# Axial attention in a wavelet kernel on eight cores: scratch image turned, output products split around the weight transposes, tail reordered

**Profile.** The page is one execution under the profiler, slowest core; times in us unless marked ns, Lnnn a source line. Parts: engine busy times, 40 slices in busy tenths (PEclk is TensorE's granted clock), DMA queues, the critical chain, the costliest instruction groups (busy, mean ns, idle before and its releaser), DMA issues.

```text
span 305.9 us, 13609 instructions; the slowest of 8 cores (300.8 to 305.9 us)
## 1 busy us (share of the span) xinstructions
PE 259.8 (85%) x5736; PEld 224.6 (73%) x5736; DVE 241.1 (79%) x477; ACT 182.1 (60%) x375; POOL 155.2 (51%) x242
## 2 busy tenths in 40 slices
PE   0896699999699899999999999996698797979964
PEld 0785677868578688888887878896587686857963
DVE  2898998799999967776787986785568788895875
ACT  3843576767467676656668686665656576545212
POOL 5365256555435564454464567675637456326400
PEclk9999999999979999999999999999979899986999
DMA  7970000700000000001012221222122301121113
GB/s 150 225 91 2 4 4 18 142 19 21 19 3 19 12 13 19 21 19 23 14 29 36 42 51 28 48 51 44 29 62 37 53 13 36 28 58 25 30 32 139
DMA packets 36952, 13.09 MB, mean 43 GB/s; under 512 B 32571, under 2 KB 34619, under 8 KB 36892
## 3 DMA queue, kind: packets, MB, share of 16 engines
q1 hardware_dynamic: 36892, 12.22, 20.2%
HBM read 6.71 MB, written 4.19 MB: 36 GB/s over the span
## 4 chain that ended last, share of the span: by engine, by line
PE 63%; ACT 11%; DVE 11%; issue 9%; DMA 3%; POOL 1%; SPq 1%; ACTq 0%; POOLq 0%; DVEq 0%
PE ps_pair L1148 16%; PE ps_out L1234 14%; PE ps_score L1177 14%; ACT prob_t L926 10%; PE ps_score L1193 9%; PE ps_pair L1221 5%; PE ps_pair L1132 3%; DVE row_max L728 2%; DMA x_rows<-in_x 2%; DVE prob L738 1%; DVE high L660 1%; DVE row_sums L841 1%; DVE high L687 1%; DVE mixed_fine L668 1%; DMA x_rows<-fine_out 1%
## 5 line engine op out<-in xcount | busy, mean ns | idle before, releaser
L926 ACT ACTIVATE prob_t<-ps_score 128x512 f32<-128x512 f32 x84 | 46.5, 595 | 54.8 <-PE ps_score L1193 54.8
L728 DVE TENSOR_REDUCE row_max<-ps_score 128x16 f32<-128x1024 f32 (+1 forms) x48 | 52.3, 1090 | 32.6 <-PE ps_score L1177 32.4
L1177 PEld LDWEIGHTS ps_score<-z_t,q_t 32*64 32x64 f32 x3072 | 39.5, 133 | 34.6 <-issue 32.5
L1177 PE MATMUL ps_score<-z_t,q_t 32*64 32x64 f32 (+1 forms) x3072 | 45.6, 231 | 18.0 <-ACT prob_t L926 9.7
L1148 PE MATMUL ps_pair<-z_t,w_score 128*128 128x128 f32 x384 | 58.2, 296 | 1.8 <-issue 1.1
L1234 PE MATMUL ps_out<-w_out,u_t 128*128 128x132 f32 x384 | 53.9, 285 | 2.4 <-issue 1.7
L1193 PE MATMUL ps_score<-wide_in,prob 128*128 128x128 f32 x336 | 47.3, 283 | 8.6 <-DVE prob L738 4.2
L1148 PEld LDWEIGHTS ps_pair<-z_t,w_score 128*128 128x128 f32 x384 | 49.0, 199 | 5.4 <-issue 2.1
L1234 PEld LDWEIGHTS ps_out<-w_out,u_t 128*128 128x128 f32 x384 | 49.3, 198 | 3.1 <-issue 1.8
L926 ACT ACTIVATE q_t<-ps_pair 128x512 f32<-128x512 f32 x48 | 28.7, 597 | 35.5 <-PE ps_pair L1148 35.4
L615 POOL TENSOR_TENSOR z<-x_centered,x_rstd 128x256 f32<-128x256 f32 x32 | 20.8, 650 | 53.2 <-ACT x_rstd L1035 51.4
(11 more groups left out here) (98 smaller groups left out, 290.7 us busy)
## 6 DMA issues: line engine op xcount, KB each, us to landing
x_rows<-in_x SPq DMA_DIRECT2D x8, 256.0 KB, 6.2
fine<-out_ring SPq DMA_DIRECT2D x24, 64.0 KB
x_in<-fine SPq DMA_DIRECT2D x24, 64.0 KB, 2.7
out<-row_diffs SPq DMA_DIRECT2D x4, 256.0 KB, 2.5
fine_out<-out_ring SPq DMA_DIRECT2D x12, 64.0 KB
x_rows<-fine_out SPq DMA_DIRECT2D x24, 32.0 KB
coarse_rows<-low SPq DMA_DIRECT2D x4, 128.0 KB
x_rows<-high SPq DMA_DIRECT2D x2, 256.0 KB, 4.4
```

What stands on the lines that cost most here:

```text
L728: nc.vector.tensor_reduce(most, src, AX.X, ALU.max).then_inc(s_max, 1)
L926: copy = lambda out, src, scale=1.0: nc.scalar.activation(out, src, ACT.Copy, scale=scale)
L1177: last = mm(ps_score[rows, s, to:to + g.length], q_t[chans, u % 2, asking], z_t[chans, p % 2, keys], start=True, stop=True)
```

**Old kernel.**

- time, median of 3 runs: 306.85 us (306.42 to 307.65)
- profiled execution: 308.04 us, span of its slowest core 305.9 us
- spans of the cores: 300.8 to 305.9 us
- TensorE (PE) busy: 259.8 us, 85%
- VectorE (DVE) busy: 241.1 us, 79%
- ScalarE (ACT) busy: 182.1 us, 60%
- GpSimd (POOL) busy: 155.2 us, 51%
- the chain that ended last: PE 63%, ACT 11%, DVE 11%, issue 9%, DMA 3%

**Computes.**

```python
def _axial_mhsa(x, p):                       # 4 heads of 32, C = 32
    for axis in (1, 2):
        X = _layernorm(x, g, b)
        Q = (X @ wq + bq).reshape(B, H, W, HEADS, KD)
        K = (X @ wk + bk).reshape(B, H, W, HEADS, KD)
        V = (X @ wv + bv).reshape(B, H, W, HEADS, KD)
        A = softmax(einsum(Q, K) * scale)    # along H for axis 1, along W for axis 2
        x = einsum(A, V).reshape(B, H, W, HEADS * KD) @ wp + bp
    return x

cur = cur + STRENGTH * _axial_mhsa(cur, lp_p)                     # low band, 32 x 32
for l in reversed(range(2)):                                     # 32 x 32, then 64 x 64
    mixed = einsum(mix_ws[l], hp)                                 # three bands
    hp_out = hp + gain * _axial_mhsa(mixed, hp_p)
    cur = _idwt2(concatenate([cur, hp_out]))
# then, along the rows of the image: trend + irfft(W . rfft(x - trend)), 64 modes
```

**Change tried.** The scratch image of the column results is stored turned (column before row), so that a column unit is stored on its own, in pieces of 128 bytes, right when it is done, and a row pair is loaded in lines of 1,024 bytes; before, a column pair was stored in lines of 1,024 bytes (256 for the coarse bands) and a row pair loaded in pieces of 128 bytes. The ring that GpSimd writes is laid out to match. In TensorE's step the four heads' output products of unit n-3 are split: the two of the first bank stay ahead of the transposes, the two of the second bank come after them, and the semaphore for VectorE is raised after the second. On VectorE the one maximum over the four banks stays a single instruction and the subtraction stays in halves; a wait is moved ahead of the maximum. The last three steps on TensorE and ScalarE are written out in a new order, and the spectral groups at the end run with one group less ahead.

```diff
 def stores_of(pair):
     seg = place_of(pair)[0]
-    return 1 if seg.rows else 4 if seg.length == QUARTER else 2
+    return 1 if seg.rows else 2 * seg.parts
...
                     if seg.length == HALF:
-                        src = fine[band].rearrange("(wh j l) i c -> wh j i l c", wh=2, j=4)[part][j]
+                        src = fine[band].rearrange("i (wh j l) c -> wh j i (l c)", wh=2, j=4)[part][j]
                     else:
-                        src = coarse[band].rearrange("(rq l) i c -> rq i l c", rq=4)[part]
+                        src = coarse[band].rearrange("i (rq l) c -> rq i (l c)", rq=4)[part]
                     rows = slice(seg.length * part, seg.length * (part + 1))
-                    sp.dma_start(lines(x_in[rows, p % 2]), src).then_inc(s_load[p % 2], 16)
+                    sp.dma_start(x_in[rows, p % 2], src).then_inc(s_load[p % 2], 16)
+
+            def store_columns(u):
+                p, seg, done = pair_with(u), segment_of(u), s_store[pair_with(u) % 2]
+                _, band, j = place_of(p)
+                cp = u - first_unit(p)
+                sp.wait_ge(s_outc, u + 1)
+                for part in range(seg.parts):
+                    if seg.fine:
+                        dst = fine[band].rearrange("(h j g cp) q c -> h j cp q g c", h=2, j=4, cp=2)[part][j][cp]
+                    else:
+                        dst = coarse[band].rearrange("(h s cp) q c -> s cp q h c", h=4, cp=2)[part][cp]
+                    rows = slice(seg.length * part, seg.length * (part + 1))
+                    sp.dma_start(dst, lines(out_ring[rows, p % 2, PART * cp:PART * (cp + 1)])).then_inc(done, 16)
...
                 if not seg.rows:
-                    to = out_ring[:, p % 2].rearrange("p (g cp c) -> p cp g c", cp=2, c=CH)[:, u - first_unit(p)]
+                    to = out_ring[:, p % 2].rearrange("p (cp g c) -> p cp g c", cp=2, c=CH)[:, u - first_unit(p)]
...
-                nc.vector.tensor_reduce(most, src, AX.X, ALU.max).then_inc(s_max, 1)
-                dve.wait_ge(s_max, u + 1)
                 if u >= 2:
                     dve.wait_ge(s_pt, 2 * (u - 1))
                 dst = prob[:, u % 2, 0:seg.columns].rearrange("p (s g k) -> p s g k", s=CHUNK, k=seg.length)
                 wide = most.unsqueeze(3).to_broadcast([PART, CHUNK, 4, seg.length])
+                nc.vector.tensor_reduce(most, src, AX.X, ALU.max).then_inc(s_max, 1)
+                dve.wait_ge(s_max, u + 1)
...
-            for n in range(-4, STEPS + 3):
+            for n in range(-4, STEPS):
                 unit_step(n)
...
+            copy_mode_dft(HEAD_GROUPS)
+            copy_transposed(STEPS - 1)
+            copy_attended(STEPS - 2)
+            copy_mode_dft(HEAD_GROUPS + 1)
+            copy_attended(STEPS - 1)
+            for g in range(HEAD_GROUPS + 2, GROUPS):
+                copy_mode_dft(g)
...
-            def outputs(u):
+            def outputs(u, bank):
...
-                for head in range(HEADS):
+                for head in range(2 * bank, 2 * bank + 2):
                     last = mm(ps_out[:, head // 2, HEAD_OUT * (head % 2):HEAD_OUT * (head % 2 + 1)], u_t[:, u % 2, PART * head:PART * (head + 1)],
                               w_out[:, g.weights, head], start=True, stop=True)
-                last.then_inc(s_out, 1)
+                if bank:
+                    last.then_inc(s_out, 1)
...
                 if segment_of(n - 3):
-                    outputs(n - 3)
+                    outputs(n - 3, 0)
                 if segment_of(n - 1):
                     transposed_weights(n - 1)
+                if segment_of(n - 3):
+                    outputs(n - 3, 1)
                 if segment_of(n - 2):
                     attended(n - 2)
...
-            for n in range(-4, STEPS + 3):
+            for n in range(-4, STEPS):
...
-                if n == STEPS:
-                    pe.wait_ge(s_sub, 2 * STEPS)
-                    mode_dft_product(HEAD_GROUPS)
-                    mode_dft_product(HEAD_GROUPS + 1)
-                if n == STEPS + 1:
-                    mode_dft_product(HEAD_GROUPS + 2)
+            outputs(STEPS - 3, 0)
+            outputs(STEPS - 3, 1)
+            pe.wait_ge(s_sub, 2 * STEPS)
+            mode_dft_product(HEAD_GROUPS)
+            transposed_weights(STEPS - 1)
+            attended(STEPS - 2)
+            mode_dft_product(HEAD_GROUPS + 1)
+            attended(STEPS - 1)
+            for u in (STEPS - 2, STEPS - 1):
+                outputs(u, 0)
+                outputs(u, 1)
...
             for g in range(HEAD_GROUPS, GROUPS):
                 spectral_product(g)
-                if g + 3 < GROUPS:
-                    mode_dft_product(g + 3)
+                if g + 2 < GROUPS:
+                    mode_dft_product(g + 2)
```

More of the change, by code:

```diff
@@ L481, in store_pair @@
                 done = s_store[p % 2]
[L482 to L487, removed]
+                if seg.length == HALF:
                     sp.dma_start(fine_out[band][j].rearrange("r p c -> p r c"), lines(ring[:, 0:PART])).then_inc(done, 16)
[L489 to L492, removed]
                 else:
@@ L526, in _ @@
             last_coarse = pair_of(True, QUARTER, BANDS, 0)
-            stores = {last_unit(p) + STORE: p for p in range(PAIRS)}
             for n in range(-STATS, STEPS + STORE):
@@ L531, in _ @@
                     load_pair(ahead)
-                p = stores.get(n)
-                if p is None:
+                u = n - STORE
+                if not segment_of(u):
                     continue
+                if not segment_of(u).rows:
+                    store_columns(u)
+                    continue
+                p = pair_with(u)
                 store_pair(p)
@@ L1065, in _ @@
                     copy_mode_dft(MODE_COPY_STEPS[n])
-                if n == STEPS:
-                    copy_mode_dft(HEAD_GROUPS)
-                    copy_mode_dft(HEAD_GROUPS + 1)
-                if n == STEPS + 1:
-                    for g in range(HEAD_GROUPS + 2, GROUPS):
-                        copy_mode_dft(g)
+            copy_mode_dft(HEAD_GROUPS)
[5 more added lines that the diff above has]
+                copy_mode_dft(g)
             for k in (0, 2, 3):
```

**Predicted.** The prediction took VectorE to set the pace between 40 and 105 us, busy 60.8 of 65 us. Its terms, 9 + 2.5 - 3 - 1 = +7.5 us, gave 314.5 us, between 304 and 323.

**Outcome.** New time over old: 1.0552, so slower.

The changed kernel takes 324.76 us (median; 323.16 to 325.01) beside 306.63 us for the kernel before in the same runs: ratio 1.0552, 95% interval 1.0504 to 1.06. The prediction was 314.5 us, between 304 and 323, so the direction was right and the time lies outside the range. The profiled execution took 325.01 us, the span of its slowest core 322.9 us.

What follows compares the result with a forecast made beforehand.

Steps and rivals of the forecast that it cites:

- the reciprocal comes 1.2 us later: VectorE, 40 to 105 us: waiting for products behind the transposes costs 8 to 12 us over 12 steps; 9 in the sum.
- A few later steps with side work: Later steps with side work, after the two VectorE-paced stretches: they add 2 to 3 us; 2.5 in the sum.
- The moved products cover TensorE's wait: TensorE, copies of transposed weights: 7.1 us wait covered, half or more returning as wait for the subtraction; 3 us gained.
- The new tail saves perhaps 1 us: End of the kernel, last steps in new order: saves perhaps 1 us.
- The turned scratch image is off the path: Loads and stores: 128-byte pieces move from loads to stores, both off the path; no effect on the time.

**Why the kernel got slower by 18 us where 7.5 were forecast.**

**The main cause is the split of the output products, half of which now stand behind the transposes of the softmax weights, by way of VectorE.** With the products put back ahead of the transposes, and all else of the change kept, the kernel took 301.2 us instead of 324.8; the split alone, on the kernel before, took 323.1 us beside 306.7. The wait that the change moved ahead of VectorE's maximum is not the cause: it is in the kernel of 301.2 us, and in one with the turned image, the new tail and the products issued as before, 309.1 us (ratio to the kernel before 1.0035, 0.9995 to 1.0075). VectorE took its instructions in the order of the program, and its reciprocal needs all four products. By the program's waits the transposes start after the first half of VectorE's subtraction, so products behind them are late by construction: VectorE stood idle 45.2 us ahead of the reciprocal on the slowest core, although sums and side work stood behind it. Four kernels that differ only in the place of the products or in VectorE's order and waits give the time over the idle time ahead of the reciprocal:

| kernel | idle ahead of the reciprocal, us | time, us |
|---|---|---|
| changed, products whole ahead of the transposes | 9.8 | 301.2 |
| changed, VectorE's sums and side work ahead of the reciprocal (steps before 40) | 23.2 | 312.0 |
| changed | 45.2 | 324.8 |
| products whole, but the reciprocal made to wait for the weighted values | 65.7 | 341.4 |

From row to row, each us of this idle time costs 0.6 to 0.8 us. The second row shows that the late products as such are harmless where VectorE has something else to do: 12.8 of the split's 23.5 us (324.76 - 301.21) came back by a new order on VectorE alone. The fourth shows that a late reciprocal is enough: TensorE's program is that of the first.

The Trainium skill says in "Perfetto Trace Analysis", section "Optimization Strategy", to take the gaps on the engine that one is optimizing, find the semaphore it waits on, and make what it depends on start sooner. Applied to VectorE, which was busy 60.8 of the 65 us from 40 to 105 us before, the change did the opposite, and the trace shows it: it took away TensorE's wait ahead of the scores (7.1 us before) and lengthened VectorE's ahead of the reciprocal (from 7.2 to 37.6 us between 50 us and the last steps).

Point by point, as the prediction put it (steps are those of the 48 units; 0 to 15 are fine columns with most of the side work, 41 to 47 fine rows with side work; stretches are medians of the eight cores):

- *In a step that VectorE bounds, the reciprocal comes 1.2 us later, 0.8 where the variances fill part of the gap; 12 such steps cost 8 to 12 us.* Right, at the upper end; the sum took 9. In step 14 the reciprocal comes 1.15 us later, measured from the subtraction (2.35 instead of 1.20 us after its start), and the step takes 6.28 instead of 5.23 us. Steps 0 to 15 as a whole take 89.9 instead of 78.4 us: +11.5, the 12 from 3 on 11.2 of it. About 1 us of this goes with the granted clock, which the prediction did not count: in step 10 TensorE's longest idle gap grew from 2.28 to 3.73 us; the clock was at 0.5 for 6.8 us on six cores, where steps 10 and 11 took 16.2 us, and for 3.4 us on the other two, where they took 15.1. One reading behind this step was off: it had the products end before the transposes begin, but in the rows they end at 100.03 us and the transposes begin at 99.90. The sum does not hang on it.
- *A few later steps with side work add 2 to 3 us.* Mis-sized, at less than half. In steps 41 to 47 the split costs 5.9 us (37.3 beside 31.4 without it). Against the kernel before only 1.2 us of that shows, since other halts, of TensorE, had made the same steps long there (36.1 us).
- *The moved products cover TensorE's wait for the copies of the transposed weights, 7.1 us, and about 3 us of that are gained.* This step failed, in its sign. The wait did vanish, but ahead of the transposes TensorE then idled 28.6 us instead of 4.9. In steps 15 to 32, where VectorE had slack, the split cost 3.5 us (83.5 beside 80.0 without it) and gained nothing. The prediction counted no cost of a late reciprocal there. VectorE had waited 22.4 us ahead of the maximum of the fine units from 50 us on, but the late reciprocal closes a loop: first half of the subtraction, transposes, second products, reciprocal, scaling, sums, next maximum. A plain fine column step of that loop takes 5.09 us, and took 4.95 before. The larger part, 2.8 of the 3.5 us, falls in steps 17 to 25, in the coarse columns and just behind them; what sets the pace there was not followed.
- *The new tail saves perhaps 1 us.* It saves nothing that can be measured: alone, a ratio of 1.0035 (0.9996 to 1.0074). In the changed kernel the time from the last maximum to the end grew from 33.3 to 37.2 us, and is 34.9 us without the split. What of this is the split and what the granted clock was not separated: its mean in this stretch was 0.86 to 0.95 on the cores of the changed kernel and 0.90 to 1.00 without the split.
- *The turned scratch image is off the path and costs or gains nothing.* Right: alone, a ratio of 1.0004 (0.9965 to 1.0044).
- *Not in the prediction:* by issuing the products in two calls the change doubles two waits on TensorE. These alone make the kernel before faster, 302.4 us beside 307.3, ratio 0.9831 (0.9786 to 0.9876), and TensorE's halts inside the scores of the row steps fall from 6.2 to 2.6 us on a core. The row that the prediction read had shown such time, 6.4 us put down to "issue" beside the 7.1, and it got no term. In the changed kernel the halts are as short (2.8 us), and the gain is covered by the split.

So the sum is, with the stretches of the kernel without the split as its base: 11.5 + 3.5 - 0.5 + 0.5 + 5.9 + 2.3 = 23.2 us for the split, less about 5 us for the second pair of waits, which makes the measured 18. The forecast had 9 + 2.5 - 3 - 1. Its main mechanism, the late reciprocal in the steps that VectorE bounds, was right; the term for TensorE's wait had the wrong sign, the later steps were sized at less than half, the tail brought nothing, and the split's +2.3 at the end had no term. The gain of the second pair of waits was not foreseen, and without it the miss would have been some 5 us larger.

**What to carry to other kernels.**

Before moving work on one engine to cover its wait, follow the semaphore that it raises: if the engine that waits for it runs in program order and has work behind that wait, the move costs there, even where that engine seems to have slack. Look for the loop through both engines, not for idle time in one. If a result has to come later, let its consumer do other work first: here that alone gave back 12.8 of 23.5 us.

Where a change splits a call that begins with waits, time the extra instructions alone as well; here they were worth 5 us with no work changed.

**What the runs showed of the hardware that I had not expected.**

TensorE can stop for 0.3 to 2.7 us in the middle of a run of matmuls that has no wait in it. In the row steps of the kernel before, and of the kernels with the turned image alone, with the new tail alone and with both, such halts came nearly once a step over seven steps, and their place moved by two or three matmuls from step to step (with both, on one core, after 47, 50, 52, 55, 57, 60 and 62 of 64). With 48 further instructions spread over the program, one a unit, the halts inside the scores fell to one or two on a core (a median of 2.6 us in sum instead of 6.2), after 60 and after 30 of 64; they came at the same two places in the changed kernel and in the one with the split undone. They go with the place in the program and not with the data that is loaded: turning the 128-byte pieces from the loads to the stores left them at their places (5.7 us).

The Trainium skill describes in "Runtime: NRT & Kernel Launch", section "Instruction fetch mechanics", that an engine's program is fetched in blocks of 256 instructions while it runs, and that crossing a boundary is mostly hidden. The traces agree with the spacing: counted along TensorE's matmuls, weight loads and waits, the 276 halts inside the scores of all ten kernels, on all cores, stand whole multiples of 256 apart, to one instruction. A fine row step has 251 of these instructions (252 with the second pair of waits), 5 fewer than 256, and two to three matmuls with their weight loads are as many; so the place moves. The profile also shows transfers on a queue that it calls instruction, each of 16,384 bytes; of the kernel before:

```profile
q8 instruction: 46, 0.75, 1.1%
```

Each of the 276 halts ended 1.0 to 1.7 us after such a transfer had landed. At the 1,593 places of the same spacing inside the scores without a halt (later than 30 us), the last one had landed at least 1.27 us before, at the median 3.1. So the times fit a TensorE that waits for its program, though no run changed the fetch alone. Why the transfers come late in these row steps, and early enough again with the second pair of waits, is not shown: there the places still lie inside the scores, after some 30 to 49 of 64, and do not halt. If the halts are this fetch, it is not hidden here: steps 41 to 47 took 36.5 us with them and 31.4 without.
